# Where the sort of a graph's edges stands beside the layers of a vision tower, and an earlier load of the first inputs

## The chip, the cores and the metric

The kernel runs on one core of one Trainium2 chip. The metric is the device time of one execution in microseconds (us), of which the median over several runs is taken; less is better. The engines are TensorE (PE in the rows), VectorE (DVE), ScalarE (ACT), GpSimd (POOL) and SyncE (SP), which only issues DMA transfers.

## What is computed

128 images of 64 x 64 pass through a chain of layers, each followed by a layernorm and a residual:

```
tower:  h = lift(image, grid); 4 x { h += w2 * relu(w1 * irfft2(W_l * rfft2(h))) }; tokens = q2 * relu(q1 * h)
l0: sigmoid attention          e0: 8 experts, top 1 with capacity, 64 -> 256 -> 64
l1: attention by L1 distance   e1: 8 experts, top 2, 64 -> 64 -> 64
l2: linear attention + MLP     e2: 8 experts, gated per image, 64 -> 128 -> 64
l3: linear attention, rmsnorm
graph: 262144 edges + 8192 loops over 8192 tokens:
       e = leaky_relu(a_src[src] + a_dst[dst]); alpha = softmax of e over the edges of a dst
       scores = mean over 4 heads of layernorm(sum alpha * h[src])
e3: 4 experts, the best 2 by scores
```

The graph layer wants its edges sorted by destination. Edges are an input and depend on no layer, so the kernel sorts them beside the layers.

## The kernel before, in words

**Stages.** The program is a row of stages with barriers between them. From the span's start: constants to 11 us, clamping of edge numbers to 42, the prelude `fno_prelude` (L226) to 186.6, the tower `fno` (L373) to 3780.4, `token_stage` (L3415) 3785.0 to 3941.2, l0 attention to 4077, first experts (e0) 4078.6 to 4671.5, l1 attention to 6738, second experts (e1) 6742.0 to 7016.5, l2 attention 7022.8 to 7245.9, third experts to 7633, l3 attention 7638.4 to 7828.8, then the graph layer and the last experts.

**Prelude.** It folds the weights of the four Fourier layers: for each layer TensorE multiplies, VectorE transposes 72 blocks (L330), SyncE stores them (L265, L268) and loads what the next layers need. In its last part SyncE also stores the projections (L273).

**Tower.** Four groups of 32 images, 4 layers each, 4 chunks a layer: 64 chunks, numbered 0 to 63. At the start of a group SyncE loads images, the grid's spectrum and two features into the buffers `xi`, `x16` and `feat` (`group_in`; L430 to L432), and TensorE waits for all three before its first matmul (L528). `xi` and `feat` are parts of the buffer `bb`. In each chunk TensorE uses the spectrum's rows (`use`, first matmul L626) and VectorE adds the result to the sum q (L864, two adds of 512 columns, here "the q add"); the next chunk's `use` waits for that add.

**The sort.** 270336 edges (2112 columns on 128 partitions) are counting-sorted in two passes, first by the low part of the destination into columns (128 bins), then by the high part into rows (65 bins). Class `EdgeRank` does it on VectorE. A pass consists of pair counts (L2630, one instruction over all 2112 columns counts two bins), an item of offsets (which needs a matmul of TensorE, L621, made when TensorE reaches the `use` of that chunk) and rank items. A rank item handles one bin in one part of the columns by four instructions: `match` (L2657), the running sum `run_up` (L2660), and `keep` (a copy, L2663, and a predicated copy, L2664). The column pass has 6 parts, 132 to 528 columns wide; the row pass has 4 parts by `ROW_CUTS`, each 528 wide, so 4 x 65 = 260 rank items. GpSimd then scatters each column with an indirect DMA, here called a send: 2112 for the first pass in the tower (L2699), 2112 for the second (L2524).

**What sets the order.** A planner, `spread_items`, deals the items of the sort to the 64 chunks of the tower. Each chunk has a budget in us (`slot_us`: 110 and 126 for a group's first chunk, 61 or 47 for a layer's first, 42 or 23 for others) and each item a cost of its own, linear in its width; items go to a chunk while they fit. VectorE runs a chunk's items ahead of its q add. Row items start at chunk `ROW_CHUNK`. `EARLY_PAIRS` pair counts of the column pass are taken out and done in the prelude, 9 after layer 1's transposes and the rest (7) after layer 2's; the tower does the remaining 12. Row items that the tower doesn't hold go elsewhere, by constants:

| row rank items in | before | change |
|---|---|---|
| tower, by the planner | 86 | 122 |
| tower's tail (`TAIL_ITEMS`, after the last q add) | 8 | 8 |
| token stage (`TOKEN_ITEMS`), beside SyncE's load of tokens and weights | 60 | 8 |
| l0 attention (`FIRST_LAYER_ITEMS`) | 16 | 16 |
| e0, norm part (`NORM_ITEMS`, two after each step of a chunk) | 8 | 8 |
| e0, units, one third of an item after a unit's gating product | 82 | 56 |
| e1, norm part | 0 | 8 |
| e1, units | 0 | 34 |

The experts (`experts`, L1196) first normalise (L1415 to L1431), then walk over units, a slice of an expert's hidden layer for a group of tiles: TensorE (L1285, first product), ScalarE (L1399, activation), VectorE (L1440, times the gate), TensorE (L1312, second product; L1320 folds). e1 has 64 units in groups of four, e0 256 in groups of 16. GpSimd's sends stand beside them: 304 in e0, 23 for each of 64 tiles in l1 attention, 128 in e1, 208 in e2. In l2 attention GpSimd makes 64 asks, small indirect DMAs of the class `Starts` (L2757).

## Time and profile before

| | |
|---|---|
| median of 3 runs | 9921.38 us |
| lowest and highest | 9911.49 and 9929.42 us |
| the profiled execution, its own time | 9912.49 us |
| its span | 9910.4 us |
| its mean granted TensorE clock | 0.874 |
| busy: TensorE, VectorE, ScalarE, GpSimd | 7804.4, 6834.7, 4660.9, 5520.2 us |
| prelude; tower | 144.0; 3592.2 us |
| token stage; e0 | 156.2; 592.9 us |
| e1; l2; l3 attention | 274.5; 223.1; 190.4 us |

The profile is one execution. Its span is what the trace covers, its own time has what lies around the span, some 2 us. A share of busy time is an average over stages with other limits, so the stages' windows are read first, and then, in a stage, who waits for whom. "busy (x n)" gives the time in which an engine worked and the number of its instructions. Where an instruction stood idle before its start, the timeline says for how long and what released it. The five busy columns of a window are TensorE's matmuls, TensorE's weight loads, VectorE, ScalarE and GpSimd.

### The profile page before, as it was taken

To read this page: it belongs to the slowest core of one execution; us is meant where nothing else is said; L and a number is where in the kernel's file an instruction comes from. 1 tells how busy PE (TensorE), PEld (TensorE's weight loads), DVE (VectorE), ACT (ScalarE), POOL (GpSimd) and SP (SyncE) were. 2 spreads that over 40 slices of the span, in tenths; PEclk is the share of its full clock that TensorE was granted. 3 is DMA by queue.
4 is the path that set the end of the run, shared out by engine and by line. 5 is a ranking of instruction groups with operands and counts; after the bars stand their busy time and mean duration, and the time that the engine had idled before them with its cause. 6 is when DMAs were issued, how large, how long until landed. Compare 5 with 4: busy or idle time off the path is not lost. (4 is left out here: it accounts for less than half of the span.)

```text
span 9910.4 us, 199204 instructions
## 1 busy us (share of the span) xinstructions
PE 7804.4 (79%) x83028; PEld 4612.5 (47%) x83028; DVE 6834.7 (69%) x10375; ACT 4660.9 (47%) x10721; POOL 5520.2 (56%) x5545
## 2 busy tenths in 40 slices
PE   4789899899989992576888888886667688888837
PEld 2466566566656651322222222223322477777732
DVE  6798888820000388587999999994544588888852
ACT  5344444444444441233788877773333333333312
POOL 0177777777777000363666666676252077777730
PEclk8899899989989995588999999997667699999966
DMA  5000100010010000000000000000100022222210
GB/s 180 21 23 25 59 25 24 25 38 23 23 50 30 31 4 26 11 2 2 2 2 2 2 2 2 2 2 1 1 1 1 19 45 47 45 45 45 51 46 9
DMA packets 275512, 246.92 MB, mean 25 GB/s; under 512 B 204721, under 2 KB 258737, under 8 KB 268916
## 3 DMA queue, kind: packets, MB, share of 16 engines
q1 hardware_dynamic: 97300, 214.07, 6.7%
q0 software_dynamic: 177312, 20.11, 3.5%
q8 instruction: 655, 10.73, 0.5%
q14 instruction: 245, 2.01, 0.1%
HBM read 174.02 MB, written 59.78 MB: 24 GB/s over the span
## 5 line engine op out<-in xcount | busy, mean ns | idle before, releaser
L2524 POOL DMA_INDIRECT sorted<-by_row_rows,r_pos x2112 | 2080.2, 985 | 2102.9 <-ACT e_xt L1371 1029.1
L2699 POOL DMA_INDIRECT sorted<-r_rows,r_pos x2112 | 2137.3, 1012 | 1102.8 <-issue 643.2
L2197 DVE TENSOR_TENSOR a_top<-bank,a_k 128x2048 f32<-128x2048 f32 x896 | 1972.5, 2278 | 8.6 <-ACT a_qs L2252 6.9
L2998 PE MATMUL bank<-g_parts,g_hot 128*128 128x256 bf16 x11088 | 1327.5, 286 | 251.3 <-issue 134.7
L2981 POOL DMA_INDIRECT g_g<-table,g_el x1188 | 1158.0, 975 | 362.2 <-issue 362.2
L2998 PEld LDWEIGHTS bank<-g_parts,g_hot 128*128 128x128 bf16 x11088 | 1133.2, 103 | 445.4 <-issue 142.7
L2399 PE MATMUL bank<-a_top,sc_pick_row 128*32 128x512 f32 x7168 | 953.2, 616 | 307.0 <-DVE a_top L2197 291.4
L2660 DVE TENSOR_TENSOR_SCAN r_work<-r_hit,r_base 128x528 f32<-128x528 bf16 (+4 forms) x1028 | 1073.2, 1044 | 33.6
L864 DVE TENSOR_TENSOR f_qa<-f_qa,bank 128x512 f32<-128x512 f32 x128 | 82.2, 683 | 1364.9 <-PE bank L635 1157.0
L2245 ACT ACTIVATE a_over<-a_k,a_qs 128x64 f32<-128x64 f32 x4096 | 1021.4, 337 | 0.0
L635 PEld LDWEIGHTS bank<-f_from_y,f_space 128*128 128x128 f32 x6144 | 719.6, 193 | 314.9 <-issue 159.1
L765 ACT ACTIVATE f_space<-bank,f_b1r 128x512 f32<-128x512 f32 x1024 | 634.5, 686 | 411.3 <-PE bank L651 411.3
L635 PE MATMUL bank<-f_from_y,f_space 128*128 128x96 f32 x6144 | 782.7, 281 | 0.0
L626 PE MATMUL bank<-f_space,f_proj 64*64 64x512 f32 x4096 | 561.4, 618 | 161.2 <-ACT f_space L765 95.5
L2664 DVE COPY_PREDICATED r_work<-r_hit,r_work 128x528 f32<-128x528 uint16 (+4 forms) x1028 | 614.0, 597 | 0.0
L2399 PEld LDWEIGHTS bank<-a_top,sc_pick_row 128*32 128x32 f32 x7168 | 151.5, 109 | 878.1 <-DVE a_top L2197 757.4
L1440 DVE TENSOR_TENSOR e_hid<-e_hid,bank 128x512 f32<-128x512 f32 x512 | 345.3, 686 | 301.1 <-ACT e_hid L1399 165.7
L3010 ACT ACTIVATE g_apart<-g_near,sc_place 128x512 f16<-128x512 f16 x462 | 307.7, 713 | 513.6 <-DMA g_near<-near 311.5
L606 PE MATMUL bank<-f_to_x,f_bb 96*32 96x128 f32 x16384 | 504.8, 285 | 31.1 <-ACT f_bb L745 30.6
L756 ACT ACTIVATE f_space<-bank 128x384 f32<-128x384 f32 x384 | 188.2, 490 | 721.1 <-PE bank L635 721.1
L651 PE MATMUL bank<-f_space,f_to_y 56*32 56x512 f32 x8192 | 502.1, 599 | 23.7 <-ACT f_space L750 20.5
L606 PEld LDWEIGHTS bank<-f_to_x,f_bb 96*32 96x32 f32 x16384 | 449.9, 114 | 85.8 <-ACT f_bb L745 34.5
(595 smaller groups left out, 11268.5 us busy)
## 6 DMA issues: line engine op xcount, KB each, us to landing
f_wm<-folded SPq DMA_DIRECT2D x16, 4608.0 KB
sorted<-r_rows,r_pos POOLq DMA_INDIRECT x2112
sorted<-by_row_rows,r_pos POOLq DMA_INDIRECT x2112, 2.1
g_near<-near SPq DMA_DIRECT2D x231, 128.0 KB
states<-g_st SPq DMA_DIRECT2D x33, 768.0 KB, 4.0
g_g<-table,g_el POOLq DMA_INDIRECT x1188
fp_raw<-t_modes SPq DMA_DIRECT2D x4, 2304.0 KB, 15.2
folded<-fp_turned SPq DMA_DIRECT2D x16, 576.0 KB, 9.4
```

What stands on the lines that cost most here:

```text
L606: last = pe.matmul(out, bb[0:96, at:at + wide], const["to_x"][:, r * P:(r + 1) * P], start=True, stop=True, skip_group_check=True)
L635: last = pe.matmul(t.bank[6 + s % 2][:, b * 96:(b + 1) * 96], rr[:, s % 3 * 2 + hf, b * P:(b + 1) * P], const["from_y"][:, hf * 96:(hf + 1 ...
L765: last = act.activation(rr[:, s % 3 * 2 + hf, :], t.bank[s % 2 * 2 + hf][:, :], ACT.Relu, bias=f.b1r[:, u % LAYERS, cg:cg + 1])
L2197: v.tensor_tensor(top[:, n % RD].rearrange("p q (h s) -> p q h s", s=S), q, kk, ALU.max).then_inc(top_done, 1)
L2245: last = act.activation(over[:, slot, q, e, :], ks[:, k % 2, e, :], ACT.Relu, scale=-1.0, bias=qs[:, k % 2, slot, at_q:at_q + 1])
L2399: last = pe.matmul(sums[k % 2][32 * q:32 * q + 32, :], t.pick_row[:, i, :], rhs, start=False, stop=(i == I16 - 1), skip_group_check=True)
L2524: p.indirect_dma_start(out=self.dst, out_offset=bass.IndirectOffsetOnAxis(ap=self.idx[:, k:k + 1], axis=0), in_=self.rows[:, k, :], in_off ...
L2660: c.link(v.tensor_tensor_scan(self.run[:, 0:n], self.hit[:, 0:n], self.hit[:, 0:n], self.base[:, i:i + 1], ALU.add, ALU.bypass))
L2664: c.link(v.copy_predicated(self.posf[:, 0:n], self.hit[:, 0:n].bitcast(mybir.dt.uint16), self.run[:, 0:n]))
L2699: p.indirect_dma_start(out=self.dst, out_offset=bass.IndirectOffsetOnAxis(ap=self.pos[:, at:at + 1], axis=0), in_=self.rows[:, part % 2, a ...
L2981: p.indirect_dma_start(out=g[:, c % GB, j, :], out_offset=None, in_=d["table"], in_offset=bass.IndirectOffsetOnAxis(ap=el[:, at, 0:1], axi ...
L2998: last = pe.matmul(out, hot[:, n % HB, k, j * P:(j + 1) * P], parts[:, k, s].rearrange("p f i -> p (f i)"), start=(k == 0 and s == 0), sto ...
```

## The change

- **Prelude and tower start.** The buffer `bb` is made with the class `Fno`, before the prelude; a weight of the prelude (`w2r`) lies in it. Once it is used up (`s_done`), SyncE loads images (512 KB) and features (2048 KB) of group 0 into it, behind the stores of layer 1. At the tower's start only the grid's spectrum is loaded; it has a semaphore of its own, for which TensorE waits later. `EARLY_PAIRS` goes from 26 to 34, so 15 counts instead of 7 stand after layer 2's transposes.
- **Parts and budgets.** `ROW_CUTS` gives parts of 560, 560, 576 and 416 columns. The budgets of the later chunks of a layer rise from 42 and 23 to 43.5 and 25, of its first chunk from 61 and 47 to 67 and 54. Row items begin at chunk 53.
- **Row items** go to other places by the table above; the last part is finished in e1 and stored from there. In e0 a unit has 0.7 of a third on average (before one), in e1 1.59 thirds.
- **Sends.** l1 has 20 for a tile (1280, before 1472), e1 112, l2 96 (new, behind the asks), e2 208, l3 112 (new).

What the planner gives, by evaluating its functions: items of the column pass in chunks 0 to 8 (in chunk 0 the counts and the offsets come first: 12 counts before, 4 now), and row items from chunk 53 on (4 keys, 33 counts, the offsets, then ranks):

```
chunks 0 to 8, before   89 44 38 36 53 30 27 27 40
chunks 0 to 8, change  102 43 38 38 54 28 28 28 38
chunks 53 to 63, before   0 12 16  9 14 16 16 17  8  8  8
chunks 53 to 63, change  13 17 15 24 15 15 15 19  9  9  9
```

The diff, cut to its core (lists of names, unchanged signatures and the loads of the row pass left out):

```diff
-        w2r = sb("w2r", [CH, LAYERS, 8 * P])
+        w2r = f.bb[0:CH, 0:LAYERS * 8 * P].rearrange("p (l m) -> p l m", l=LAYERS)
...
                     if l + 2 < LAYERS:
                         sp.dma_start(raw[:, l % 2, :], d["modes"][l + 2]).then_inc(raw_in[l % 2], 16)
+                    if l == 1:
+                        sp.wait_ge(s_done, 1)
+                        sp.dma_start(f.images(), d["image_y"][0].rearrange("y b x -> y (b x)")).then_inc(f.first_in, 16)
+                        sp.dma_start(f.feats(), d["features"][0]).then_inc(f.first_in, 16)
                 sp.wait_ge(proj_ready, 1)
                 for l in range(LAYERS):
...
         dram = lambda name, shape: t.nc.dram_tensor(name, shape, F32, kind="Internal").ap()
+        self.bb = sb("bb", [P, GI * 4 * 48])
+        self.first_in = t.sem("first_in")
         self.folded = dram("folded", [LAYERS, 2, 2, CH, 2, KYG * KX * 2 * CH])
...
         self.h = dram("tower_h", [P, TILES, D])
+    def images(self):
+        return self.bb[0:S, 0:GI * S]
+    def feats(self):
+        return self.bb[:, GI * S:3 * GI * S]
...
                     if gi >= 1:
                         sp.wait_ge(a_done, 32 * LAYERS * gi)
-                    sp.dma_start(xi, d["image_y"][gi].rearrange("y b x -> y (b x)")).then_inc(g_loaded, 16)
-                    sp.dma_start(x16, d["grid_spectrum"]).then_inc(g_loaded, 16)
-                    sp.dma_start(feat, d["features"][gi]).then_inc(g_loaded, 16)
+                        sp.dma_start(xi, d["image_y"][gi].rearrange("y b x -> y (b x)")).then_inc(g_loaded, 16)
+                        sp.dma_start(feat, d["features"][gi]).then_inc(g_loaded, 16)
+                    sp.dma_start(x16, d["grid_spectrum"]).then_inc(spectrum_in, 16)
                 def weights_in(u):
...
                 def prologue(gi):
-                    pe.wait_ge(g_loaded, 48 * (gi + 1))
-                    if gi >= 1:
+                    if gi == 0:
+                        pe.wait_ge(f.first_in, 32)
+                    else:
+                        pe.wait_ge(g_loaded, 32 * gi)
                         pe.wait_ge(o_moved, 2 * gi)
...
                         pe.matmul(t.bank[6 + n % 2][:, :], f.proj0[:, n // 4 * P:n // 4 * P + P], feat[:, n * 512:(n + 1) * 512], start=True, stop=True).then_inc(q0_done, 1)
                     pe.wait_ge(x0_moved, gi + 1)
+                    pe.wait_ge(spectrum_in, 16 * (gi + 1))
                     for b in range(PAIRS):
                         i = gi * PAIRS + b
...
+    if late is not None:
+        ranks, first_item, per_norm, unit_items, lead, rate = late
+        last_item = first_item + CK * per_norm + unit_items
+        parts_due = range(first_item // ROW_BINS, last_item // ROW_BINS)
+    if beside is not None:
+        scatter, first_send, sends = beside
+        fetched = first_send == 0
...
+            if late is not None:
+                @block.sync
+                def _(sp):
+                    if fetched:
+                        scatter.fetch(sp, loaded)
+                        for part in range(TOWER_PARTS, parts_due[0]):
+                            ranks.store(sp, part, row_out)
+                    for n, part in enumerate(parts_due):
+                        sp.wait_ge(row_placed, n + 1)
+                        ranks.store(sp, part, row_out)
+                    sp.wait_ge(row_out, 16 * (len(parts_due) + (parts_due[0] - TOWER_PARTS if fetched else 0)))
             if beside is not None:
-                scatter, first_send, sends = beside
-                if late is not None:
-                    @block.sync
-                    def _(sp):
-                        scatter.fetch(sp, loaded)
-                        for part in range(TOWER_PARTS, ROW_PARTS):
-                            if part >= EARLY_PARTS:
-                                sp.wait_ge(row_placed, part - EARLY_PARTS + 1)
-                            late.store(sp, part, row_out)
-                        sp.wait_ge(row_out, 16 * (ROW_PARTS - TOWER_PARTS))
                 @block.gpsimd
                 def _(p):
-                    if late is not None:
+                    if fetched:
                         p.wait_ge(loaded, 16)
...
-                        late_whole(2 * i)
+                        late_whole(per_norm * i)
...
-                    if late is not None:
-                        late_whole(2 * i + 1)
+                    if late is not None and per_norm > 1:
+                        late_whole(per_norm * i + 1)
...
                 def late_whole(j):
-                    k = ROW_PARTS * ROW_BINS - NORM_ITEMS - UNIT_ITEMS + j
-                    late.row_rank(v, c, k)
+                    k = first_item + j
+                    ranks.row_rank(v, c, k)
                     if k % ROW_BINS == ROW_BINS - 1:
...
-                def late_third(n):
-                    j, third = divmod(n - 8, 3)
-                    k = ROW_PARTS * ROW_BINS - UNIT_ITEMS + j
-                    if 0 <= j < UNIT_ITEMS:
-                        late.row_third(v, c, k, third)
-                        if third == 2 and k % ROW_BINS == ROW_BINS - 1:
-                            v.sem_inc(row_placed, 1)
+                def late_thirds(n):
+                    for m in range(int((n - lead) * rate), int((n + 1 - lead) * rate)):
+                        j, third = divmod(m, 3)
+                        k = first_item + CK * per_norm + j
+                        if 0 <= j < unit_items:
+                            ranks.row_third(v, c, k, third)
+                            if third == 2 and k % ROW_BINS == ROW_BINS - 1:
+                                v.sem_inc(row_placed, 1)
...
             @block.gpsimd
             def _(p):
                 found.ask(p, where_in, asked)
+                by_row.send_some(p, first_send, sends, sent)
+                p.wait_ge(sent, 16 * sends)
             @block.tensor
             def _(pe):
...
+            @block.gpsimd
+            def _(p):
+                by_row.send_some(p, first_send, sends, sent)
+                p.wait_ge(sent, 16 * sends)
...
-TILE_SENDS = 23
+TILE_SENDS = 20
...
-SECOND_SENDS = 128
+SECOND_SENDS = 112
+FLOW_SENDS = 96
...
+LAST_SENDS = 112
...
-ROW_CUTS = (0, 528, 1056, 1584, COLS)
+ROW_CUTS = (0, 560, 1120, 1696, COLS)
...
-WIDEST = 528
+WIDEST = max(hi - lo for cuts in (COLUMN_CUTS, ROW_CUTS) for lo, hi in zip(cuts, cuts[1:]))
...
-EARLY_PAIRS = 26
+EARLY_PAIRS = 34
...
-ROW_CHUNK = 54
+ROW_CHUNK = 53
...
-UNIT_ITEMS = 82
+UNIT_ITEMS = 56
...
-        return 23 if u % LAYERS == LAYERS - 1 else 42
+        return 25 if u % LAYERS == LAYERS - 1 else 43.5
...
-    return 47 if u % LAYERS == LAYERS - 1 else 61
+    return 54 if u % LAYERS == LAYERS - 1 else 67
...
-    costs = [5.0] * ROW_PARTS + [2.5] * ROW_PAIRS + [6.0] + [0.4 + 0.0042 * WIDEST] * (ROW_PARTS * ROW_BINS)
+    costs = [5.0] * ROW_PARTS + [2.5] * ROW_PAIRS + [6.0] + [0.4 + 0.0042 * (hi - lo) for lo, hi in zip(ROW_CUTS, ROW_CUTS[1:]) for _ in range(ROW_BINS)]
...
-TOKEN_ITEMS = ROW_PARTS * ROW_BINS - TOWER_ROWS - TAIL_ITEMS - FIRST_LAYER_ITEMS - NORM_ITEMS - UNIT_ITEMS
-EARLY_PARTS = (TOWER_ROWS + TAIL_ITEMS + TOKEN_ITEMS + FIRST_LAYER_ITEMS) // ROW_BINS
+TOKEN_ITEMS = max(8, 2 * ROW_BINS - TOWER_ROWS - TAIL_ITEMS - FIRST_LAYER_ITEMS)
+EARLY_ITEMS = TOWER_ROWS + TAIL_ITEMS + TOKEN_ITEMS + FIRST_LAYER_ITEMS
+SECOND_UNIT_ITEMS = ROW_PARTS * ROW_BINS - EARLY_ITEMS - 2 * NORM_ITEMS - UNIT_ITEMS
...
-                    beside=(by_row, 0, FIRST_SENDS), late=ranks)
-            side.close()
+                    beside=(by_row, 0, FIRST_SENDS), late=(ranks, EARLY_ITEMS, 2, UNIT_ITEMS, 8, 3 * UNIT_ITEMS / 240))
+            sent = FIRST_SENDS + TILES * TILE_SENDS
...
-                    beside=(by_row, FIRST_SENDS + TILES * TILE_SENDS, SECOND_SENDS))
-            l2_attention(t, w["a2_q"][:], w["a2_kv"][:], w["a2_ln1_g"][:], w["a2_ln1_b"][:], w["a2_w1"][:], w["a2_w2"][:], w["a2_ln2_g"][:], w["a2_ln2_b"][:], Starts(t, sending, d, start))
+                    beside=(by_row, sent, SECOND_SENDS), late=(ranks, EARLY_ITEMS + NORM_ITEMS + UNIT_ITEMS, 2, SECOND_UNIT_ITEMS, 0, 3 * SECOND_UNIT_ITEMS / 64))
+            sent += SECOND_SENDS
+            side.close()
+            l2_attention(t, w["a2_q"][:], w["a2_kv"][:], w["a2_ln1_g"][:], w["a2_ln1_b"][:], w["a2_w1"][:], w["a2_w2"][:], w["a2_ln2_g"][:], w["a2_ln2_b"][:], Starts(t, sending, d, start), by_row, sent, FLOW_SENDS)
+            sent += FLOW_SENDS
...
-                    beside=(by_row, COLS - THIRD_SENDS, THIRD_SENDS))
+                    beside=(by_row, sent, THIRD_SENDS))
+            sent += THIRD_SENDS
+            l3_attention(t, w["a3_norm1"][:], w["a3_q"][:], w["a3_kv"][:], w["a3_out"][:], w["a3_norm2"][:], by_row, sent, LAST_SENDS)
...
-        l3_attention(t, w["a3_norm1"][:], w["a3_q"][:], w["a3_kv"][:], w["a3_out"][:], w["a3_norm2"][:])
```

How the order of instructions moves, at three places. VectorE, end of the prelude and start of the tower, before (L2630 are pair counts, L330 transposes, the branches end the stage):

```order
L330 STREAM_TRANSPOSE fp_turned<-bank 128x64 x72
L2630 SCALAR_TENSOR_TENSOR r_work,r_base<-r_pos 128x2112 x7
L330 STREAM_TRANSPOSE fp_turned<-bank 128x64 x72
L64 UNCONDITIONAL_BRANCH
L803 UNCONDITIONAL_BRANCH
L2630 SCALAR_TENSOR_TENSOR r_work,r_base<-r_pos 128x2112 x12
```

and with the change:

```order
L334 STREAM_TRANSPOSE fp_turned<-bank 128x64 x72
L2665 SCALAR_TENSOR_TENSOR r_work,r_base<-r_pos 128x2112 x15
L334 STREAM_TRANSPOSE fp_turned<-bank 128x64 x72
L64 UNCONDITIONAL_BRANCH
L819 UNCONDITIONAL_BRANCH
L2665 SCALAR_TENSOR_TENSOR r_work,r_base<-r_pos 128x2112 x4
```

Eight counts moved from the start of the tower to ahead of the last transposes. VectorE in the unit loop of e1, before (L1440 is the gating product, L1446 spreads the gates of the next group, L1469 adds a group's output):

```order
L1440 TENSOR_TENSOR e_hid<-e_hid,bank 128x512 x3
L1469 TENSOR_TENSOR e_acc<-e_acc,bank 128x256
L1440 TENSOR_TENSOR e_hid<-e_hid,bank 128x512
L1446 COPY e_each<-e_thirds 128x512
L1440 TENSOR_TENSOR e_hid<-e_hid,bank 128x512 x3
```

and with the change (L1464, L1470 and L1494 are the same three lines, L2692 to L2699 the steps of a rank item):

```order
L1464 TENSOR_TENSOR e_hid<-e_hid,bank 128x512
L1470 COPY e_each<-e_thirds 128x512
L2692 TENSOR_SCALAR r_hit<-r_key,sc_iota 128x416
L2695 SCALAR_TENSOR_TENSOR r_work<-r_hit,r_base 128x416
L1464 TENSOR_TENSOR e_hid<-e_hid,bank 128x512
L2698 COPY r_base<-r_work 128x1
L2699 COPY_PREDICATED r_work<-r_hit,r_work 128x416
```

One or two thirds of an item now stand between two gating products that followed each other. GpSimd from e0 on, before (L2524 are sends, L2757 the asks of l2 attention):

```order
L2524 DMA sorted<-by_row_rows,r_pos 270337x2 x1472
L2524 DMA sorted<-by_row_rows,r_pos 270337x2 x128
L2757 DMA start<-place,s_where 128x1 x64
L2524 DMA sorted<-by_row_rows,r_pos 270337x2 x208
```

and with the change:

```order
L2558 DMA sorted<-by_row_rows,r_pos 270337x2 x1280
L2558 DMA sorted<-by_row_rows,r_pos 270337x2 x112
L2793 DMA start<-place,s_where 128x1 x64
L2558 DMA sorted<-by_row_rows,r_pos 270337x2 x96
L2558 DMA sorted<-by_row_rows,r_pos 270337x2 x208
L2558 DMA sorted<-by_row_rows,r_pos 270337x2 x112
```

The 96 stand in l2 attention behind the asks, the last 112 in l3 attention, where GpSimd had nothing to do.

## Rows read from the trace of the kernel before

**Rows 1.** Windows by stage; columns: window, length, engines busy (instructions), granted clock, DMA share, GB/s

```profile
188.00:3780.00 3592.00, 3183.27 (x50888) 2161.91 (x50888) 1958.04 (x3823) 1571.51 (x2904) 2137.28 (x2112) 0.93 0.10 30
3785.00:3941.00 156.00, 0.00 (x0) 0.00 (x0) 149.27 (x241) 0.00 (x0) 0.00 (x0) 0.50 0.12 37
6742.00:7016.00 274.00, 190.07 (x736) 89.17 (x736) 102.95 (x164) 82.37 (x140) 128.24 (x128) 0.72 0.01 1
7030.00:7114.00 84.00, 58.17 (x469) 41.96 (x468) 59.97 (x131) 37.02 (x61) 64.73 (x64) 0.64 0.02 1
7115.40:7245.50 130.10, 79.58 (x512) 52.45 (x512) 89.04 (x180) 53.65 (x85) 0.00 (x0) 0.60 0.26 1
7638.00:7829.00 191.00, 125.01 (x960) 97.76 (x960) 120.17 (x298) 66.76 (x122) 0.00 (x0) 0.57 0.00 1
```

**Rows 2.** Timeline of VectorE in chunk 0: start, us, engine, line, operation, [idle before, releaser]

```profile
286.44 0.42 DVE L2650 TENSOR_TENSOR_SCAN r_base<-bank,r_hist 128x128 f32<-128x128 f32 x1 [67.77 <-PE bank L621]
...
287.65 0.26 DVE L2657 TENSOR_SCALAR r_hit<-r_key,sc_iota 128x132 bf16<-128x132 bf16 x1
...
288.88 0.26 DVE L2657 TENSOR_SCALAR r_hit<-r_key,sc_iota 128x132 bf16<-128x132 bf16 x1
```

**Rows 3.** Timeline of VectorE in the token stage, two items in a row

```profile
3896.86 0.36 DVE L2657 TENSOR_SCALAR r_hit<-r_key,sc_iota 128x528 bf16<-128x528 bf16 x1
...
3899.45 0.36 DVE L2657 TENSOR_SCALAR r_hit<-r_key,sc_iota 128x528 bf16<-128x528 bf16 x1
```

**Rows 4.** Timeline of VectorE, last counts and transposes of the prelude

```profile
133.67 2.31 DVE L2630 SCALAR_TENSOR_TENSOR r_work<-r_pos 128x2112 bf16<-128x2112 bf16 x1
...
150.43 9.56 DVE L330 STREAM_TRANSPOSE fp_turned<-bank 128x64 f32<-128x64 f32 x72
```

**Rows 5.** Timeline of SyncE's queue, first load of the tower

```profile
188.26 0.48 SPq L430 DMA_DIRECT2D f_bb<-t_image_y  x1
```

**Rows 6.** Timeline of TensorE, first matmul of the tower

```profile
201.79 7.02 PE L528 MATMUL bank<-f_from_y,f_bb 64*128 64x24 f32 x32 [44.81 <-DMA f_bb<-t_features]
```

**Rows 7.** Waits of TensorE from 285 to 1000: releaser, us in all, times, longest

```profile
PE bank L626 <- DVE f_qa L864: 61.6, 3, 45.7
```

**Rows 8.** Timeline of VectorE and TensorE in a chunk without sorting

```profile
2194.52 1.28 DVE L864 TENSOR_TENSOR f_qa<-f_qa,bank 128x512 f32<-128x512 f32 x2 [44.22 <-PE bank L635]
...
2210.57 1.09 PE L626 MATMUL bank<-f_space,f_proj 64*64 64x512 f32 x8 [1.36 <-ACT f_space L765]
```

**Rows 9.** Timeline of SyncE's queue, last load of the token stage

```profile
3811.00 0.43 SPq L3421 DMA_DIRECT2D sw_gat_ln_beta<-w_gat_ln_beta  x1
```

**Rows 10.** Waits of TensorE in the units of e0, 4200 to 4640

```profile
PE bank L1312 <- DVE e_hid L1440: 65.6, 54, 8.8
PE bank L1285 <- ACT e_hid L1399: 24.1, 14, 1.7
```

**Rows 11.** Waits of VectorE in the norm part of e1, 6742 to 6835

```profile
DVE e_var L1425 <- ACT e_sq L1356: 4.5, 4, 1.1
DVE e_mean L1430 <- ACT e_var L1360: 1.1, 4, 0.3
```

**Rows 12.** Timeline of e1's units

```profile
6906.97 0.69 DVE L1440 TENSOR_TENSOR e_hid<-e_hid,bank 128x512 f32<-128x512 f32 x1 [3.88 <-ACT e_hid L1399]
...
6910.52 0.42 DVE L1469 TENSOR_TENSOR e_acc<-e_acc,bank 128x256 f32<-128x256 f32 x1 [2.87 <-PE bank L1320]
6911.00 0.96 POOL L2524 DMA_INDIRECT sorted<-by_row_rows,r_pos  x1 [0.30 <-issue]
...
6911.90 0.38 PE L1296 MATMUL bank<-e_gate_t,sw_pick_pairs 32*128 32x512 bf16 x1 [0.36 <-DVE e_hid L1440]
```

**Rows 13.** The page's costliest groups: instructions, busy us, mean ns, idle before

```profile
L2197 DVE TENSOR_TENSOR a_top<-bank,a_k 128x2048 f32<-128x2048 f32 x896 | 1972.5, 2278 | 8.6 <-ACT a_qs L2252 6.9
```

**Rows 14.** Timeline of VectorE, last instruction of l2 attention

```profile
7244.79 0.69 DVE L1834 TENSOR_TENSOR h<-h,a_c 128x512 f32<-128x512 f32 x1
```

**Rows 15.** The page's DMA issues: number, us from issue to landing

```profile
sorted<-by_row_rows,r_pos POOLq DMA_INDIRECT x2112, 2.1
```

32 lines of the change are left out of this document (16 added, 16 removed).

## Prediction

> **What bounds the kernel now.** I read the windows of the stages first [rows 1]. The stages are parted by barriers, so each is an account of its own. In the tower TensorE is busy 3183 of 3592 us and VectorE 1958. In the token stage (3785 to 3941) VectorE is busy 149 of 156 us with the edge sort and no other compute engine works at all. In the second experts VectorE has 103 of 274 us, in l3 attention 120 of 191. So sorting is paid in full in the token stage and may be cheap in the tower and the second experts. Busy shares don't settle that: an item of the sort costs nothing only if it ends before VectorE's next instruction for the layer is due. So I then read the timeline for single gaps, and the waits for who is late.
>
> **The price of an item.** A rank item is four VectorE instructions back to back. The starts of two items in a row lie 1.23 us apart at 132 columns [rows 2] and 2.59 at 528 [rows 3]. That is 0.00343 us a column: 1.68 at 264, 2.21 at 416, 2.70 at 560, 2.76 at 576.
>
> **Prelude and start of the tower: +5.7.** Ahead of the last 72 transposes VectorE makes 7 pair counts, from 133.67 to 150.43, 2.39 us each, and the transposes follow without idle [rows 4]; the last stores of the stage come behind them. So counts put ahead of them delay its end in full: 8 x 2.39 = +19.2. In return TensorE no longer awaits images and features. SyncE issues them from 188.26 [rows 5], and TensorE's first matmul comes at 201.79, released by the features [rows 6]: -13.5. The load is moved up on SyncE's queue, between the stores of layers 1 and 2, where VectorE sets the pace; I take nothing for that, and at most it gives the 13.5 back. The spectrum keeps its place and is small. Bounds of the net: -13.5 (the counts are free) and +19.2 (the early load gains nothing).
>
> **Tower, chunks 0 to 7: +38.7.** By the planner's table the chunks 0 to 7 hold 344 items before, of which 12 are counts and one the offsets, so 331 ranks; now 359, of which 4 are counts, so 354 ranks. The 23 more are of the 264-column part: 23 x 1.68 = +38.7. The counts that left chunk 0 give nothing back, because VectorE idles 67.77 us behind them, until TensorE has made the offsets' product at 286.4 [rows 2]. The ranks that follow are bare: TensorE waits 61.6 us in three waits for VectorE's q add, the longest 45.7 [rows 7]. Those 23 items are spared later, where they cost nothing. Bounds: 0 and 38.7.
>
> **Tower, the rest: +4.3.** From chunk 8 on TensorE sets the pace. In a chunk without sorting VectorE idles 44.22 us before its q adds, and they end at 2195.80, and TensorE uses the sum at 2210.57, 14.8 us later [rows 8]. The new row plan asks 15 items of most chunks from 53 on, 15 x 2.70 = 40.5: free. The chunks of 24 and of 19 items (65 and 51 us) are the first of a layer, where the spectrum's work gives VectorE more time. One thing is not free: the row offsets now stand in chunk 55 behind 7 counts, and TensorE waits for them inside the chunk. 7 x 2.39 = 16.7, 1.2 for the offsets' own instructions (286.44 to 287.65 [rows 2]) and 0.4 for their product as an estimate, less the 14.8: +3.5 (0 to 18). The 8 tail items, which stand bare, are 32 columns wider: 8 x 0.11 = +0.8.
>
> **Token stage: -127.8.** 60 items become 8. SyncE issues its last load at 3811.00 [rows 9], 26 us after the start, and 8 items, now of the 576-column part, take 8 x 2.76 = 22. So the stage becomes the loads', 28.4 us with some 2 for the last to land, where it was 156.2. Bounds -134 (22 us are left) and -121 (35 are).
>
> **l0 attention and the first experts' norm: +4.0.** 16 and 8 items stay on VectorE's chain, 48 columns wider: 24 x 0.167.
>
> **First experts, units: -39.** VectorE had 82 items of 2.59 here (212 us) and will have 33 of 2.76 and 23 of 2.21 (142): 70 us are relieved. TensorE waits 65.6 us there for VectorE's gating product [rows 10]. Three waits of 8.8, 26.4 together, I lay to the guard of the output, which stays; what remains is 39. Bounds -65.6, and 0 since the next one late is ScalarE, with 24.1 us of waits in the same window.
>
> **Second experts: +31.** In the norm part VectorE waits 4.5 and 1.1 us for ScalarE [rows 11]; 8 items of 2.21 (17.7) use these up and leave +12. In the units a group of four has gaps of 3.88 and 2.87 us on VectorE [rows 12], and a third of an item takes 0.74 us, so most fit. But TensorE already waits 0.36 us for the gating product after the first unit of a group, and thirds that fall before it are paid: 1.59 thirds x 0.74 x 16 groups = +19. Bounds 0 and 34 x 2.21 = 75.
>
> **Sends: 0.** The 192 sends taken from l1 and the 16 from the second experts free GpSimd, for which nobody waits there: l1 is VectorE's product of 2278 ns, with 8.6 us of idle ahead of all 896 [rows 13]. In l2 the 96 sends stand behind the 64 asks, which are done by 7114 [rows 1]; I let them begin at 7115.4. One takes 128.24 / 128 = 1.00 us [rows 1] and 0.30 of issue [rows 12], so 96 take 125 us, end at 7240.2 and land 2.1 later [rows 15], at 7242.3; the stage's VectorE work ends at 7245.5 [rows 14]. They are hidden by 3 us. If that cover goes, every 0.01 us of a send costs 1 us. In l3, 112 x 1.30 = 146 of 191.
>
> **Sum.** 5.7 + 38.7 + 4.3 - 127.8 + 4.0 - 39 + 31 = -83.1; from the profiled execution's 9912.5 this gives 9829.4. That execution is 8.9 below the median and inside the three runs (9911.5 to 9929.4), so I add half of the 8.9: **9834**.
>
> **Rivals.**
> A: the new budgets of the early chunks cost nothing, and the 8 counts run in slack of the folding. For: VectorE idles 67.77 us in chunk 0. Against: that gap ends before the ranks begin, and the transposes have no idle ahead of them [rows 4]. -57.9: 9776.
> B: the second experts pay each moved third in full. For: the loop is handed between three engines with waits of 0.3 to 3.9 us, so a delay can travel. Against: the two long gaps. +56: 9890.
> C: the first experts get no relief, as the waits pass to ScalarE. +39: 9873.
> D: sends and VectorE's instructions exclude each other in l2 and l3. Then 96 x 1.00 of sends and VectorE's 89.0 take 185 us where 130.1 are [rows 1], +55, and 112 with 120.2 take 232 of 191, +41. With +96 it is 9930, no change. Against: from 7030 to 7114 the asks keep GpSimd busy 64.73 and VectorE is busy 59.97 of the same 84 us [rows 1]; they overlap by 40 at least. The Trainium skill, "SBUF — State Buffer", section "SBUF: two separate sides", calls the port pair that VectorE and GpSimd share an exclusive lock, held for a whole instruction, against VectorE instructions in a two-port mode or with two SBUF inputs. By that rule D would be likely; the trace, with 124.7 busy us in 84, does not agree for this kind of GpSimd instruction.
> E, the slow side: the sort can't use VectorE's gaps beside matmul loops. Then the 36 ranks moved into the tower cost 36 x 2.70 = 97, and the second experts 56 more: 9834 + 153 = 9987. It decides from the point where a chunk's sorting passes the 44.22 us of idle and the 14.8 behind it. Against: the plan asks 40.5 [rows 8].
>
> **Chances.** Forecast 0.62, A 0.08, B 0.12, C 0.08, D 0.06, E 0.04. A measurement of this kernel can tell about 0.2%, 20 us, from no change. Forecast, A, B and C are all faster by more: 0.90; D is the same: 0.06; E is slower: 0.04. The range takes in A, B and C, which the bounds of the single terms reach too (first experts -26 and second experts -31 on one side; row offsets +14, token stage +7 and part of B on the other): 9772 to 9892. D, E and the tails stay out, under 0.2.
>
> **What would show it.** Right: the prelude 19 us longer; TensorE's first matmul at the tower's start; its waits for the q add some 39 us longer in chunks 0 to 7, none from chunk 8 on but one of 3 or 4 in chunk 55; a token stage of 28 us; in the first experts TensorE's wait for the gating product near 27; second experts 31 longer; l2 and l3 unchanged with GpSimd busy in them. Wrong: a token stage above 40 us takes the largest term down; last chunks of the tower that run longer than those without sorting are E; l2 longer by 20 us or more is D; second experts longer by over 60 are B.

## The result, and the profile after

| | before | changed |
|---|---|---|
| median of 18 runs | 9915.32 us (9901.64 to 9929.42) | 9899.35 us (9886.99 to 9910.41) |
| ratio, 95% interval | | 0.9983 (0.9976 to 0.9989) |
| the profiled execution, its span | 9912.49; 9910.4 us | 9901.73; 9899.3 us |
| granted TensorE clock, mean | 0.874 | 0.866 |

The kernel is faster, by 16 us (0.17%; the interval does not reach 1) and not by the 87 that were forecast; 9899 lies 7 us above the upper end of the range. The profiled executions differ by 11.1 us in their spans. By stages, from barrier to barrier, against the terms of the sum:

| stage | before | changed | difference | forecast |
|---|---|---|---|---|
| prelude | 144.0 | 163.2 | +19.2 | +19.2 |
| tower | 3592.2 | 3624.3 | +32.1 | -13.5 + 38.7 + 4.3 = +29.5 |
| token stage | 156.2 | 28.1 | -128.1 | -127.8 |
| l0 attention | 135.3 | 138.2 | +2.9 | +2.7 |
| first experts | 592.9 | 575.8 | **-17.1** | -37.7 |
| l1 attention | 2057.6 | 2060.0 | +2.4 | 0 |
| second experts | 274.5 | 343.7 | **+69.2** | +31 |
| l2 attention | 223.1 | 229.5 | **+6.4** | 0 |
| third experts, l3 attention | 384.9; 190.4 | 383.9; 190.6 | -0.8 | 0 |

All else makes +2.7. So the stages up to l0 attention came as worked out, and what is missing, 72 us, lies in three places: 38 in the second experts, 21 in the first, 6 in l2 (7 are small change). The windows of the changed kernel, same columns as in [rows 1]: early chunks of the tower, token stage, units of the first experts, norm part and units of the second, l2:

```profile
295.00:814.00 519.00, 392.48 (x5488) 269.61 (x5488) 477.48 (x1446) 171.57 (x317) 277.47 (x234) 0.86 0.05 13
3836.80:3865.00 28.20, 0.00 (x0) 0.00 (x0) 21.18 (x32) 0.00 (x0) 0.00 (x0) 0.50 0.63 204
4110.00:4573.00 463.00, 399.31 (x1376) 112.45 (x1376) 325.10 (x535) 184.53 (x304) 251.35 (x237) 0.85 0.02 2
6654.00:6753.00 99.00, 45.54 (x192) 39.95 (x192) 62.34 (x97) 17.84 (x27) 66.54 (x64) 0.50 0.02 1
6753.00:6998.00 245.00, 192.14 (x544) 60.16 (x544) 124.89 (x237) 64.53 (x113) 50.84 (x49) 0.60 0.01 2
7004.00:7234.00 230.00, 140.03 (x992) 95.89 (x992) 153.92 (x320) 93.69 (x150) 163.32 (x160) 0.61 0.21 2
```

and the same parts of the kernel before, where [rows 1] do not have them already (chunks 0 to 7 from the first rank item on, units of the first experts, norm part and units of the second, l2 as a whole):

```profile
286.00:769.00 483.00, 387.76 (x5492) 264.64 (x5490) 442.06 (x1354) 172.22 (x318) 245.44 (x210) 0.89 0.05 13
4183.00:4663.00 480.00, 383.19 (x1374) 107.02 (x1372) 390.21 (x636) 184.55 (x304) 265.17 (x237) 0.90 0.02 2
6742.00:6830.00 88.00, 45.55 (x192) 39.94 (x192) 46.56 (x65) 17.84 (x27) 60.20 (x58) 0.50 0.02 1
6830.00:7016.00 186.00, 144.53 (x544) 49.23 (x544) 56.40 (x100) 64.53 (x113) 68.04 (x71) 0.83 0.01 1
7022.00:7246.00 224.00, 140.31 (x992) 96.00 (x992) 153.56 (x320) 93.73 (x150) 65.15 (x64) 0.61 0.18 1
```

Read the units of the second experts in both: the same 544 matmuls keep TensorE busy 144.5 us before and 192.1 now, and the granted clock (the last column but two) is 0.83 before and 0.60 now. The stretch is 59 us longer, and 48 of them are matmuls that take longer. In the first experts the matmuls grow from 383.2 to 399.3 us at a clock of 0.85 for 0.90. A clock of 0.50 is 1.2 GHz and 1.00 is 2.4 GHz, and a stretch in between has both. The timeline of TensorE in a group of the changed second experts shows one at 1.2 GHz, where four matmuls of L1309 take 2.08 us; in the kernel before, the same four (there L1285) took 1.13 us, as the last line shows:

```profile
6857.21 2.08 PE L1309 MATMUL bank<-e_xt,sw_e_w 64*128 64x512 f32 x4
6859.22 0.60 PE L1320 MATMUL bank<-e_gate_t,sw_pick_pairs 32*128 32x512 bf16 x1
6860.65 0.60 PE L1320 MATMUL bank<-e_gate_t,sw_pick_pairs 32*128 32x512 bf16 x1 [0.82 <-DVE e_hid L1464]
6861.18 1.96 PE L1331 MATMUL bank<-e_gate_f,sw_e_b 24*64 24x512 f32 x2
6863.07 1.98 PE L1336 MATMUL bank<-e_hid,sw_e_w 128*64 128x512 f32 x4
```

```profile
6906.99 1.13 PE L1285 MATMUL bank<-e_xt,sw_e_w 64*128 64x512 f32 x4 [1.72 <-ACT e_hid L1399]
```

The waits of TensorE in the early chunks of the changed tower (300 to 1050), which answer to [rows 7], and then in the whole units of the first experts, changed (4110 to 4573) and before (4183 to 4663):

```profile
PE bank L642 <- DVE f_qa L880: 91.0, 4, 73.0
PE bank L702 <- DVE f_qa L880: 21.6, 2, 13.6
```

```profile
PE bank L1336 <- DVE e_hid L1464: 37.7, 29, 8.6
PE bank L1309 <- ACT e_hid L1423: 24.1, 14, 1.7
```

```profile
PE bank L1312 <- DVE e_hid L1440: 71.1, 59, 8.8
PE bank L1285 <- ACT e_hid L1399: 24.1, 14, 1.7
```

TensorE waits 33 us more for the q add in the tower (112.6 in both lines together; before, 61.6 and another 18.2 at the second place) and 33 us less for the gating product in the first experts. The relief in the first experts was thus there, and 16 us of it went into slower matmuls: -33 and +16 make the -17 of the table. The last instruction of l2 attention and the first of the next stage on VectorE, in the changed kernel and in the kernel before, and GpSimd's last send in l2:

```profile
7223.39 0.96 POOL L2558 DMA_INDIRECT sorted<-by_row_rows,r_pos  x1 [0.30 <-issue]
...
7226.42 0.69 DVE L1861 TENSOR_TENSOR h<-h,a_c 128x512 f32<-128x512 f32 x1
7236.58 1.22 DVE L1439 TENSOR_REDUCE e_mean<-h 128x16 f32<-128x1024 f32 x1 [9.46 <-PEq L72]
```

```profile
7248.40 1.22 DVE L1415 TENSOR_REDUCE e_mean<-h 128x16 f32<-128x1024 f32 x1 [2.92 <-PEq L72]
```

VectorE idles 9.46 us between the stages where it idled 2.92. GpSimd's last send ended at 7224.35 and VectorE's work at 7227.1, so the sends were hidden by some 3 us, as forecast. What came behind them was not in the sum: the trace also holds, outside the views, GpSimd's own drain at the end of the stage. It lasts from 7225.68 to 7233.57, 7.9 us, and the barrier waits for it.

### The profile page after: what moved, and what is told of

Same layout as the page of the kernel before. It is cut to its first block and busy times, and to the rows that moved or that the text cites. A ratio compares the mean times of both kernels' runs of the same rounds, so it can differ in the third digit from the quotient of the medians.

```text
span 9899.3 us, 199234 instructions
## 1 busy us (share of the span) xinstructions
PE 7887.8 (80%) x83028; PEld 4645.0 (47%) x83028; DVE 6833.7 (69%) x10375; ACT 4661.2 (47%) x10721; POOL 5516.5 (56%) x5545
## 5 line engine op out<-in xcount | busy, mean ns | idle before, releaser
L2695 DVE TENSOR_TENSOR_SCAN r_work<-r_hit,r_base 128x528 f32<-128x528 bf16 (+7 forms) x1028 | 1073.3, 1044 | 33.6
L2699 DVE COPY_PREDICATED r_work<-r_hit,r_work 128x528 f32<-128x528 uint16 (+7 forms) x1028 | 615.6, 599 | 0.0
L1464 DVE TENSOR_TENSOR e_hid<-e_hid,bank 128x512 f32<-128x512 f32 x512 | 342.4, 685 | 312.4 <-ACT e_hid L1423 135.2
## 6 DMA issues: line engine op xcount, KB each, us to landing
folded<-fp_turned SPq DMA_DIRECT2D x16, 576.0 KB, 11.1
```

What stands on the lines that cost most here:

```text
L2695: c.link(v.tensor_tensor_scan(self.run[:, 0:n], self.hit[:, 0:n], self.hit[:, 0:n], self.base[:, i:i + 1], ALU.add, ALU.bypass))
L2699: c.link(v.copy_predicated(self.posf[:, 0:n], self.hit[:, 0:n].bitcast(mybir.dt.uint16), self.run[:, 0:n]))
```

## Experiments

The suspects: the clock, the thirds between the gating products, the drain, and beside them the two prices that the forecast had right, which can be had back (the counts in the prelude, the ranks in the early chunks).

**Run e1_gaps.** The unit items of the second experts stand where VectorE has its long gaps.

```diff
                 def late_thirds(n):
-                    for m in range(int((n - lead) * rate), int((n + 1 - lead) * rate)):
+                    dealt = range(int((n - lead) * rate), int((n + 1 - lead) * rate))
+                    if units == 4:
+                        g, s = divmod(n, 4)
+                        more = 1 if g < 6 else 0
+                        at = 6 * g + min(g, 6)
+                        dealt = range(at, at + 3 + more) if s == 2 else range(at + 3 + more, at + 6 + more) if s == 3 else range(0)
+                    for m in dealt:
```

> The changed kernel, with the 34 row items of the second experts' units put elsewhere in the same loop: not one or two thirds behind every gating product, but three thirds (a whole item) behind the third product of a group and three behind the fourth, where VectorE has its two long gaps. The same number of instructions. In the changed kernel the units take 241.5 us (183.9 before) and TensorE's clock is 0.50 to 0.67 in them (0.84 over the same units before). Theory C (clock): the thirds delay gating products, TensorE's pauses grow, and the chip grants it 1.2 GHz where it had 2.4; most of the 57.7 us are matmuls of 2.08 instead of 1.13 us. Then the units take 184 to 195 us with a clock near 0.84, and the whole is 45 to 57 us faster than the changed kernel. Rival P (path): VectorE's thirds are on the path wherever they stand, and the clock only follows; then the units stay at 230 to 245 us. Rival S (state): the low clock comes from the work before the units; then matmuls stay at 2.08 us and the units above 220 us.

Measured: 9843.78 us, ratio to before 0.9930 (0.9912 to 0.9948), 56 us less than the changed kernel. The units of the second experts:

```profile
6758.00:6950.00 192.00, 148.06 (x544) 48.73 (x544) 126.59 (x239) 64.54 (x113) 50.50 (x50) 0.82 0.01 2
```

As much work of VectorE (126.6 us) as in the changed kernel (124.9) in 192 us instead of 245, the matmuls back at 148 us, the clock at 0.82. P and S fall: the sort does not cost its time wherever it stands, and what ran before the units was the same. C's figures came (192 us at 0.82, 56 us in all). How it looks inside a group, on VectorE:

```profile
6882.11 0.42 DVE L1500 TENSOR_TENSOR e_acc<-e_acc,bank 128x256 f32<-128x256 f32 x1 [2.40 <-PE bank L1344]
...
6883.55 1.28 DVE L1464 TENSOR_TENSOR e_hid<-e_hid,bank 128x512 f32<-128x512 f32 x2
6884.75 0.32 DVE L2698 TENSOR_SCALAR r_hit<-r_key,sc_iota 128x416 bf16<-128x416 bf16 x1
...
6888.77 0.69 DVE L1464 TENSOR_TENSOR e_hid<-e_hid,bank 128x512 f32<-128x512 f32 x1 [1.86 <-issue]
```

The three gating products come without a stop, then a whole item, and 1.86 and 2.40 us of idle time are still left over.

**Run e1_half.** `TOKEN_ITEMS = 25`: half of these items leave the units, the rest stay dealt out as in the change.

> The changed kernel with 17 of the second experts' 34 unit items done in the token stage instead; the thirds are placed as in the changed kernel, at half the rate (0.8 a unit). P says that each third is paid: 57.7 / 34 = 1.70 us an item, units 183.9 + 17 x 1.70 = 213 us. C says that it depends on which clock is granted: if pauses are short enough, units of 190 to 200 with a clock above 0.75; if not, 225 and more with a clock below 0.65. In between would speak for P. The token stage grows from 28.1 to about 25 items x 2.76 = 69 us in either.

**Run units_bare.** `TOKEN_ITEMS = 98`, `UNIT_ITEMS = 0`: no sorting in the units of either experts stage.

> The changed kernel with no sorting at all in the units of the first and of the second experts; the 90 items are done in the token stage (65 x 2.76 + 33 x 2.21 = 252 us there, 98 items in all). Second experts: all theories say that the units come back to 184 us with a clock of 0.84. First experts: in the changed kernel TensorE waits 37.5 us for the gating product in the units (65.6 before), but its clock fell from 0.90 to 0.86, so that the units took 462 us instead of 480.6. If VectorE's sorting were all that TensorE lacks there, the waits fall to the 26 us of the guard and the units to some 451 us. Theory C0: the clock takes part back again, since TensorE is busier: the low clock lasts 135 us or more of the units and they take 450 to 462 us. Rival: with VectorE free the clock is high throughout and the units fall to 430 us or less.

**Run bare_norm.** As units_bare, and no items in the second experts' norm part either (`TOKEN_ITEMS = 106`, `late=None` there).

> The changed kernel with the second experts wholly as in the kernel before (no items in norm part or units; 106 items in the token stage), only with 112 sends beside them. In the run without unit items the units took 219.5 us with a clock of 0.632, although VectorE did nothing there but its own work; before, 186.7 us and 0.829 (both counted from the first copy of the gates to the stage's end). Theory L (lot): which clock the same loop gets hangs on how it falls against the chip's decisions, and is not settled by VectorE's load; then it may be either near 187 or near 219 here. Rival N (norm items): the whole items of the norm part spoil the start of the units; then it is near 187 with 0.83. Only 219 tells the two apart. The norm part is 88 us in both.

**Run before_again.** The kernel before, unchanged.

> The kernel before, profiled once more. Second experts' units 186.7 us and 0.829 if the clock's pattern belongs to the program; anything between 187 and 220 if it is drawn anew in each execution. First experts' units 489.4 us, fourth experts 268.9 and l3 attention 190.4, for which other runs of the changed kernel gave 269 to 275 and 185.7 to 190.7.

Measured, one execution each: 9913.61, 10044.57, 10063.08 and 9913.26 us, the middle two with 90 and 98 more items bare in the token stage (270.1 us long in the last of them). The units of the second experts in the four:

```profile
6788.00:7007.00 219.00, 171.49 (x544) 54.31 (x544) 90.57 (x170) 64.54 (x113) 48.47 (x49) 0.69 0.01 2
```

```profile
6927.00:7147.00 220.00, 183.72 (x544) 58.86 (x544) 57.37 (x101) 64.54 (x113) 45.94 (x48) 0.63 0.01 1
```

```profile
6945.00:7142.00 197.00, 156.52 (x544) 51.29 (x544) 56.72 (x101) 64.54 (x113) 52.31 (x55) 0.77 0.01 1
```

```profile
6830.70:7017.00 186.30, 144.55 (x544) 49.24 (x544) 56.48 (x100) 64.61 (x113) 68.04 (x71) 0.83 0.01 1
```

e1_half took 219 us at 0.69, between C's two values. Its expectation had given such a result to P (213 us), but P had fallen with e1_gaps, where all 34 items stand in the loop at 192 us. What is left is that the clock need not end at one of C's two values.

The second of the four, units_bare, went against every theory. VectorE has 57 us of its own work there, as in the kernel before, and nothing of the sort, and still the units take 220 us at a clock of 0.63. All theories had said 184. So the theory C as I wrote it is only half of it. With the thirds between the gating products the units took 245 us, without any 220, so 25 us may be theirs; the other 34, 220 against 186, are a lower clock in a loop that has no sorting in it at all. bare_norm, with the norm items gone too, lies between (197 us, 0.77), where L had named only the two ends and N the lower. before_again gives the same 186.3 us, 144.55 us of matmuls and 0.83 as the first profile, and its first experts, fourth experts and l3 attention are within 0.4 us as well. The clock first rises 91.9 us after the stage's start in one of the two profiles and 91.8 in the other, and its later steps lie at the same places as well. So these two executions ran alike. That every execution of a program does so isn't shown, and the times speak against it: nine executions of the kernel before, timed beside the later runs, went from 9887.75 us at a mean clock of 0.878 to 9923.85 at 0.871, the longer ones at the lower clock. That spread of 36 us is as large as the difference between 186 and 220, and no profile shows in which stages it lies.

In the first experts units_bare shows this:

```profile
4308.00:4756.00 448.00, 385.50 (x1376) 107.96 (x1376) 204.11 (x318) 184.53 (x304) 231.36 (x241) 0.87 0.02 1
```

With no sorting they take 448 us, near the lower end of what C0 had (450 to 462), not 430 as its rival. TensorE still waits 28.3 us for the gating product there, so the 26.4 that the prediction laid to the guard of the output were about right. By the windows of the units that is 480, 463 and 448 us for 82, 56 and 0 items: taking 26 items away (70 us of VectorE's work) gave 17 us, the 56 others (142 us) only 15.

**Run pairs26_flow80.** `EARLY_PAIRS = 26`, `FLOW_SENDS = 80`, `LAST_SENDS = 128`.

> The changed kernel with two edits that lie in different stages. (1) EARLY_PAIRS back to 26: 8 pair counts return from the prelude to the start of the tower, images and features stay loaded early. The prelude should fall from 163.2 to 144.0 us; in the tower VectorE idles some 60 us in chunk 0 behind the counts, which takes the 8 x 2.39 for nothing, and the planner then gives 14 ranks fewer to chunks 0 to 7 (340 against 354), 14 x 1.68 = 23.5 us less, of which chunk 8 (44 items against 38) gives back some 5. Expected: -19 and -18 us. Rival: counts in the tower's start delay the ranks, then the 19 us are only moved from the prelude into chunk 0. (2) l2 attention makes 80 sends and l3 attention 128, for 96 and 112. In the changed kernel l2's VectorE work ends 223 us after the stage's start as before, but the stage ends 6.7 us later: GpSimd leaves its last send at 7224.35 and then drains for 7.9 us. With 16 sends fewer (20 us) the drain is hidden: l2 falls from 229.5 to 223.1 us. Rival: the drain is paid in any stage with sends in its second half, and l2 stays above 228. l3's 128 sends take 167 us and with 8 of drain 175 of 190, unchanged. All in all -43 us, 9856.

Measured: 9850.38 us, ratio to before 0.9939 (0.9920 to 0.9957), 49 us less than the changed kernel where 43 were expected. Its prelude, tower and l2, and the end of VectorE's idle time in chunk 0:

```profile
42.50:186.60 144.10, 56.27 (x140) 29.04 (x140) 108.14 (x356) 129.07 (x113) 0.00 (x0) 0.76 0.76 233
188.30:3798.50 3610.20, 3202.34 (x50888) 2173.73 (x50888) 2062.87 (x3968) 1573.37 (x2904) 2136.83 (x2112) 0.93 0.09 29
6965.60:7188.30 222.70, 140.01 (x992) 95.82 (x992) 153.84 (x320) 93.77 (x150) 146.29 (x144) 0.61 0.21 2
```

```profile
276.41 0.42 DVE L2685 TENSOR_TENSOR_SCAN r_base<-bank,r_hist 128x128 f32<-128x128 f32 x1 [57.63 <-PE bank L637]
```

The prelude is back at 144.1 (-19), the tower at 3610.2 (-14, expected -18), and 57.63 us of idle are left behind 12 counts: the counts are free there. l2 is back at some 223 us: with 16 sends fewer the drain, here 6.6 us from 7164.9 on, ends under VectorE's last work, and the rival (a drain that is paid anyhow) falls. The second experts took 338.3 us against 343.7, their units 239.5 at the same low clock, in a second program with the change's thirds:

```profile
6719.70:6959.20 239.50, 186.35 (x544) 58.51 (x544) 125.01 (x237) 64.61 (x113) 50.87 (x49) 0.63 0.01 2
```

This run, e1_half and e1_gaps can be set side by side, which takes away the rival that they came into the loop at another point of the clock's course. In all three the clock fell 12 us before the stage began (the windows start there), stayed at 0.50 for the norm part and the first units, and rose 104 us after the stage's start. In order, e1_gaps, e1_half, pairs26_flow80:

```profile
6648.40:6764.20 115.80, 54.10 (x262) 45.12 (x261) 64.17 (x100) 23.59 (x35) 70.51 (x68) 0.50 0.02 1
6678.00:6793.80 115.80, 54.05 (x261) 45.07 (x260) 64.19 (x100) 23.58 (x35) 70.54 (x68) 0.50 0.02 1
6609.00:6724.80 115.80, 54.11 (x261) 45.11 (x261) 64.18 (x100) 23.59 (x35) 70.45 (x68) 0.50 0.02 1
```

From the same start the units then had 0.82 with the items in the gaps, 0.69 with half of them between the products and 0.63 with all of them there.

**Run best26.** The pieces together: gaps (now for 36 items, so 12 groups have a third more instead of 6), `EARLY_PAIRS = 26`, 80 and 128 sends, and

```diff
     u, ch = divmod(n, CHUNKS)
+    if 0 < n < 9:
+        return 42 if ch else 61
     if ch:
         return 25 if u % LAYERS == LAYERS - 1 else 43.5
...
-TOKEN_ITEMS = max(8, 2 * ROW_BINS - TOWER_ROWS - TAIL_ITEMS - FIRST_LAYER_ITEMS)
+TOKEN_ITEMS = 10
...
-SECOND_UNIT_ITEMS = ROW_PARTS * ROW_BINS - EARLY_ITEMS - 2 * NORM_ITEMS - UNIT_ITEMS
+SECOND_UNIT_ITEMS = ROW_PARTS * ROW_BINS - EARLY_ITEMS - NORM_ITEMS - 4 - UNIT_ITEMS
...
-                    beside=(by_row, sent, SECOND_SENDS), late=(ranks, EARLY_ITEMS + NORM_ITEMS + UNIT_ITEMS, 2, SECOND_UNIT_ITEMS, 0, 3 * SECOND_UNIT_ITEMS / 64))
+                    beside=(by_row, sent, SECOND_SENDS), late=(ranks, EARLY_ITEMS + NORM_ITEMS + UNIT_ITEMS, 1, SECOND_UNIT_ITEMS, 0, 3 * SECOND_UNIT_ITEMS / 64))
```

> The changed kernel with what the runs so far point to. (1) The second experts' unit items in VectorE's two long gaps. (2) EARLY_PAIRS 26 and, for chunks 1 to 8, the budgets of the kernel before; 331 ranks in chunks 0 to 7 against 354. (3) 80 sends in l2 and 128 in l3. (4) In the second experts' norm part one whole item a chunk instead of two; of the 4 that leave, 2 go to the token stage, which has 6 us to spare beside its loads, 2 into the gaps of the units. Against the changed kernel: units of the second experts -54, prelude -19, tower -14 (measured with 340 ranks) and another 9 x 1.68 = -15, l2 -6.7, norm part -8 (4 items of 2.21 fill the 5.6 us of waits and leave 3 of the 11): 9783. If the clock of the second experts falls by chance of phase, their units are at 219 instead of 191 and it is 9811. If the planner's early chunks set the time of GpSimd's sends and so hold up the row pass, the tower does not fall by those 15.

**Run best19.** The same with `EARLY_PAIRS = 19` (and 50 for 40 in the planner's line on the offsets, so that they stay in chunk 0).

> The same with EARLY_PAIRS 19: no pair counts behind layer 2's transposes at all, all of the rest in chunk 0. VectorE's idle time in chunk 0 is some 60 us behind 12 counts; 7 more take 16.8 of it. Prelude 144.0 - 16.8 = 127.3 us, and the tower unchanged or, with 13 ranks fewer in chunks 0 to 7, up to 10 us shorter: 9783 - 17 to - 27, about 9762. Rival: ScalarE, which makes counts of its own in the prelude until 3 us before its end, is the one that ends it; then the prelude does not fall below 144 and it is 9783.

Measured: best26 9782.61 us, ratio to before 0.9875 (0.9852 to 0.9897), expected 9783; best19 **9755.86** us, 0.9851 (0.9832 to 0.9869), expected 9762. Units of the second experts in the two:

```profile
6704.00:6893.00 189.00, 143.98 (x544) 47.51 (x544) 130.31 (x247) 64.55 (x113) 54.88 (x52) 0.84 0.01 2
```

```profile
6680.60:6867.00 186.40, 142.49 (x544) 47.32 (x544) 129.77 (x246) 64.61 (x113) 54.08 (x52) 0.86 0.01 2
```

By stages best26 has 145.0 in the prelude, 3591.6 in the tower (-33 against the change, expected -29), 279.9 in the second experts (-64) and 223.2 in l2. That the sum came out to the us is in part luck: the first experts took 588.5 us instead of 575.8, on which it had not reckoned, and l1, the third experts, l3 attention and the stage behind it gave 13 us back, on which it had not reckoned either. In best19 the 16.8 us were not where I had them: the prelude stayed at 143.3, and the tower gave 21 (3570.8), which is more than the 10 allowed and near the 22 that 13 ranks fewer cost at the prediction's own 1.68 each. The timeline of VectorE says why the prelude stays: without the counts its last transposes wait for TensorE, which has not made their input.

```profile
148.99 1.17 DVE L334 STREAM_TRANSPOSE fp_turned<-bank 128x64 f32<-128x64 f32 x8 [15.95 <-PE bank L298]
```

So of the counts behind layer 2's transposes about the first seven lie in a gap of 16 us, and each one more costs 2.4 us, which is what the change paid with eight. The rival was right on the prelude's number, 144, and wrong on the engine. Both runs lie below the change and the kernel before.

## Why the forecast was wrong

**Right by their size:** the counts in the prelude (+19.2, both), the load (TensorE's first matmul at 207.59, 0.2 us after the tower begins; the prelude gave nothing back, since it grew by the counts alone, though only some 10.5 of the 13.5 us were left at VectorE's first rank), the ranks in the early chunks (window 519 us against 483, +36 for +38.7, while TensorE's waits grew by 33), the tower's end with the late offsets, the token stage (to 0.3 us), l0.

**Second experts, +69 for +31.** The norm part took +11 (99 against 88 us) where +12 was worked out. The step that failed is "1.59 thirds x 0.74 x 16 groups = +19" for the units, which measured +58. It priced the delay of the products and left TensorE's clock at what it was before, 0.83. The matmuls alone took 48 us more. The delay itself, by TensorE's waits for the gating product, was 10.5 us (14.6 before, 25.1 after), less than the 19. By the prediction's own sign, second experts over 60 us longer, this was rival B. Its price (+87) was also nearer to the +69 than the forecast's 31, but its mechanism, each third paid in full, is taken away by e1_gaps: all thirds are done there and 53 us are back.

**First experts, units -17 for -39.** The step is "what remains is 39, and it is what I take". The waits for VectorE did fall, by 33 us, so the term was 6 too large as it stood; the 16 us of slower matmuls (383.2 to 399.3) were not in the sum at all. C had asked for waits that pass to ScalarE, and these are 24.1 us before and after.

**l2, +6.4 for 0.** "They are hidden by 3 us" was so for the sends. The step lacked what GpSimd does after the last of them. I had counted issue and landing. The trace of the kernel before does hold such drains behind the last sends of its stages (7.6 us from 6722.3 on in l1, 8.0 in the third experts), but each ends before the stage's other work does, and no row that I read showed one.

**D** did not come. In l2 VectorE was busy 153.92 us with 160 indirect DMAs beside it and 153.56 with 64, and a send took 0.96 us with VectorE at work as before. The Trainium skill, "SBUF — State Buffer", section "SBUF: two separate sides", would have the two lock each other out for certain VectorE instructions, those with two SBUF inputs only where GpSimd's instruction reads SBUF; these runs show no trace of it for DMA issues. **A** fell with the prelude and the waits, **E** with the tower: from chunk 8 to its end it lost only some 6 us with 36 ranks more.

**On the clock.** TensorE's wait for ScalarE in the loop of 544 matmuls is the same 24.1 us in all ten profiles (14 waits of 1.72 us). What else goes with the clock, in the units of the second experts:

| run | items in the units | wait for the gating product | matmuls busy | clock | length |
|---|---|---|---|---|---|
| before, before_again | none | 14.6 | 144.5 | 0.83 | 186 |
| bare_norm | none | 13.0 | 156.5 | 0.77 | 197 |
| units_bare | none | 8.3 | 183.7 | 0.63 | 220 |
| e1_gaps | 34, in the gaps | 15.6 | 148.1 | 0.82 | 192 |
| best26; best19 | 36, in the gaps | 16.8; 16.5 | 144.0; 142.5 | 0.84; 0.86 | 189; 186 |
| e1_half | 17, between the products | 19.5 | 171.5 | 0.69 | 219 |
| changed; pairs26_flow80 | 34, between the products | 25.1; 25.6 | 192.1; 186.4 | 0.60; 0.63 | 245; 240 |

With items in the loop a longer wait for the product goes with a lower clock. Without them the shortest wait has the lowest. The Trainium skill, "TensorE: Matmul & The Clock Gate", section "HAM oscillation — how this bites in real kernels", describes loops in which a recurring wait of TensorE for a DMA, of 3 to 5 us, sends the clock down in each round. The loop here has a recurring wait too, a shorter one of 1.72 us in each group, and its clock does go up and down. But the same waits for ScalarE stood in the kernel before at 0.83 and in units_bare at 0.63, so the rule doesn't say which of the two a program gets.

**What stays open:** what decides that. For the placing the evidence is good: items in the gaps had the high clock in three programs of three, items between the products a low one in three of three, and e1_gaps, e1_half and pairs26_flow80 came to it from the same course of the clock. But the runs without items, high, middle and low, say that placing is not all, and of one program only the kernel before was profiled twice. That the whole 33 us between 186 and 220 belong to the change as such can't be said either: units_bare is another program. In the first experts no run moved the items within the loop, so why their matmuls grew by 16 us is not shown. 56 items dealt out in the same way took 463 us of units in the changed kernel and 10 to 13 more in the two best runs. In best19:

```profile
4036.60:4509.80 473.20, 410.09 (x1376) 115.11 (x1376) 324.04 (x535) 184.78 (x304) 249.08 (x237) 0.83 0.02 2
```

## What to carry to other kernels

Work dealt to an engine's idle time goes best where that time lies in one piece, behind the last product of a run and not between two products that another engine waits for; here the same 34 items cost 58 us dealt out evenly and about 5 in the gaps. A forecast for a loop in which TensorE pauses regularly should carry the loop at both clocks in its range: here that alone was worth 33 us, twice the whole measured gain. And when work is moved ahead of a barrier to "free" places, look at what the place frees first: a gap of 16 us took seven counts for nothing and the idle time of chunk 0, of which 58 us were still left, took twelve, while the eight that stood elsewhere cost all of their time.

## What the runs showed of the hardware

- The same loop of 64 units, with nothing else on TensorE, VectorE and ScalarE, ran at a mean clock of 0.63 in one program (units_bare) and 0.83 in another (the kernel before), though TensorE waited no longer in the first: 24.1 us for ScalarE in both, 8.3 against 14.6 for VectorE. Two profiles of the kernel before agreed to the second digit; over nine executions of it the mean clock of the whole went from 0.871 to 0.878, and the time from 9923.85 down to 9887.75 us.
- Sorting thirds between products that TensorE waits for went with a clock of 0.63 (pairs26_flow80), the same items in VectorE's long gaps with 0.82 (e1_gaps), from the same course of the clock ahead of the loop.
- GpSimd took 7.9 us to drain at l2's end when its last indirect DMA instruction had ended 1.3 us earlier, and the barrier waited for it. With 16 sends fewer, 20 us, it took 6.6 us under VectorE's last work and cost nothing.
- 2.5 MB of loads issued between the stores of two layers of the prelude cost nothing that can be seen: prelude 144.0 before and 144.1 with them (pairs26_flow80).
